# Attention over the batch: queries read from PSUM, output bias by TensorE, residual by DMA

## The edit

- The queries are no longer copied to SBUF. `ps_q` holds those of all 8 rows of a step in four banks of PSUM, and `products` reads them there; only keys and relative scores go to `kd`. TensorE makes the queries of the next step in pairs of rows, when the current step's products of both rows are done (`q_made`).
- To make room, `ps_x` and `ps_in` have half their banks: one buffer for the turned x, which shares a bank with the relative scores (also single), and two for keys and values. `ps_oT` and `ps_out` share a bank.
- The output bias is a column block of `bias_rows`, and each output row gets one more bf16 matmul.
- `res` is loaded with x by a DMA of its own, a second read of the same rows; GpSimd's `residual` is gone. The next load of x waits for the turned rows alone.

```diff
@@ -1104,6 +1104,7 @@
     FD = 2 * C
     FK = FD + H * REL
     F = FK + C
+    KR = FK - C
     R0 = L_CLIP - (S1 - 1)
     LAG = 1
     HC = P // D
@@ -1127,15 +1128,14 @@
         wi = m.sb("wi", [P, CC, F])
         wo = m.sb("wo", [P, CC, C])
         rel_bd = m.sb("rel_bd", [P, HC, REL])
-        bias_in = m.sb("bias_in", [1, F])
-        bias_rest = m.sb("bias_rest", [1, F])
-        bias_part = m.sb("bias_part", [1, SPLITS, F], BF16)
-        bias_rows = m.sb("bias_rows", [P, F], BF16)
+        bias_in = m.sb("bias_in", [1, F + C])
+        bias_rest = m.sb("bias_rest", [1, F + C])
+        bias_part = m.sb("bias_part", [1, SPLITS, F + C], BF16)
+        bias_rows = m.sb("bias_rows", [P, F + C], BF16)
         bias_q = m.sb("bias_q", [P, CC])
-        bias_out = m.sb("bias_out", [P, C])
         xin = [m.sb(f"xin{u}", [P, S1, C]) for u in range(2)]
         xT = [m.sb(f"xT{u}", [P, S1, CC, P]) for u in range(2)]
-        qkd = [m.sb(f"qkd{u}", [P, S1, FK]) for u in range(2)]
+        kd = [m.sb(f"kd{u}", [P, S1, KR]) for u in range(2)]
         v = [m.sb(f"v{u}", [P, S1, C]) for u in range(2)]
         prod = [m.sb(f"prod{u}", [P, S1, H, D]) for u in range(2)]
         sc = m.sb("sc", [P, S1, S1, H])
@@ -1150,15 +1150,19 @@
         neg_rstd, offset = m.sb("neg_rstd", [P, S1]), m.sb("offset", [P, S1])
         power, eps, minus = m.sb("power", [P, S1]), m.sb("eps", [P, S1]), m.sb("minus", [P, S1])
         beat = m.sb("beat", [P, 1])
-        ps_x = m.ps("ps_x", [P, 2, HALF])
-        ps_in = m.ps("ps_in", [P, 2, 2, HALF])
-        ps_oT = m.ps("ps_oT", [P, HALF])
-        ps_out = m.ps("ps_out", [P, HALF])
+        ps_q = m.ps("ps_q", [P, S1, C])
+        ps_xr = m.ps("ps_xr", [P, 2, C])
+        ps_x, ps_rel = ps_xr[:, 0, :], ps_xr[:, 1, :]
+        ps_in = m.ps("ps_in", [P, 2, HALF])
+        ps_oo = m.ps("ps_oo", [P, 2, C])
+        ps_oT, ps_out = ps_oo[:, 0, :], ps_oo[:, 1, :]
 
         const_in, preset = m.sem("const_in"), m.sem("preset")
         w_turned, w_set = m.sem("w_turned"), m.sem("w_set")
         x_in = m.sems("x_in", 2)
+        res_in = m.sems("res_in", 2)
         x_turned, xT_set = m.sem("x_turned"), m.sem("xT_set")
+        q_made = m.sem("q_made")
         in_made, in_set = m.sem("in_made"), m.sem("in_set")
         qk_set, sc_set = m.sem("qk_set"), m.sem("sc_set")
         soft = m.sem("soft")
...
@@ -1211,11 +1215,16 @@
             for part in empty:
                 sp.dma_start(part, zeros[:, :]).then_inc(zeros_out, 16)
 
+            def residual(s):
+                at_least(sp, y_out[s.slot], 16 * s.uses)
+                sp.dma_start(res[s.slot][:, :, :], xs[s.n]).then_inc(res_in[s.slot], 16)
+
             def body(s, first, _):
                 if not isinstance(s.n, int) or s.n >= 2:
                     store(s.plus(-2))
+                residual(s)
                 if not isinstance(s.n, int) or s.n + 2 < STEPS:
-                    sp.wait_ge(res_set, s.n + 1)
+                    sp.wait_ge(x_turned, S1 * (s.n + 1))
                     load(s.plus(2))
 
             steps(sp, body)
@@ -1248,13 +1257,6 @@
                 pool.wait_ge(rstd_set, 3 * s.n + 2)
                 pool.tensor_tensor(offset[:, :], mean[:, :, 0], neg_rstd[:, :], ALU.mult).then_inc(rstd_set, 1)
 
-            def residual(s):
-                pool.wait_ge(x_in[s.slot], 16 * (s.uses + 1))
-                pool.wait_ge(x_turned, S1 * (s.n + 1))
-                at_least(pool, y_out[s.slot], 16 * s.uses)
-                pool.tensor_tensor(res[s.slot][:, :, :], xin[s.slot][:, :, :],
-                                   bias_out[:, :].unsqueeze(1).to_broadcast([P, S1, C]), ALU.add).then_inc(res_set, 1)
-
             def weighted(s, t, k, summed):
 
                 if t == 0:
@@ -1273,13 +1275,9 @@
                     weighted(s, t, t, S1 * s.n + t - 1)
                     if t == 1 and not (isinstance(s.n, int) and s.n == 0):
                         scale(s.plus(-1))
-                    if t == 5:
-                        residual(s.plus(1))
 
             def body(s, first, more):
-                if first:
-                    residual(s)
-                else:
+                if not first:
                     outputs(s.plus(-1))
                 pool.wait_ge(soft, SOFT * s.n + SOFT)
                 pool.wait_ge(exp_done, s.n + 1)
@@ pe: turn, project and out @@
-            def turn(s, t):
-                at_least(pe, xT_set, S1 * s.n + t - 1)
+            def turn(s, t, event):
+                at_least(pe, xT_set, S1 * s.n + t)
+                at_least(pe, in_set, event)
                 if t == 0:
                     pe.wait_ge(x_in[s.slot], 16 * (s.uses + 1))
                 for c in range(CC):
-                    mm = pe.transpose(ps_x[:, t % 2, c * P:(c + 1) * P], xin[s.slot][:, t, c * P:(c + 1) * P], ident[:, :])
+                    mm = pe.transpose(ps_x[:, c * P:(c + 1) * P], xin[s.slot][:, t, c * P:(c + 1) * P], ident[:, :])
                 mm.then_inc(x_turned, 1)
 
+            def fill(of, t, bank, f0, f1):
+                for c in range(CC):
+                    pe.matmul(bank, xT[of.slot][:, t, c, :], wi[:, c, f0:f1], start=(c == 0), stop=False)
+                return pe.matmul(bank, ones[:, :], bias_rows[:, f0:f1], start=False, stop=True)
+
             def project(event, t, s, values):
 
                 at_least(pe, in_set, event - 1)
-                jobs = []
                 if s is not None:
                     pe.wait_ge(xT_set, S1 * s.n + t + 1)
-                    jobs += [(s, 0, 0, FD), (s, 1, FD, FK)]
+                    if values is None and t == 0:
+                        pe.wait_ge(rows_in, 16 * SPLITS)
+                    mm = fill(s, t, ps_in[:, t % 2, 0:C], C, FD)
                 if values is not None:
-                    jobs += [(values, 1, FK, F)]
-                for of, half, f0, f1 in jobs:
-                    bank = ps_in[:, t % 2, half, f0 - half * FD:f1 - half * FD]
-                    for c in range(CC):
-                        pe.matmul(bank, xT[of.slot][:, t, c, :], wi[:, c, f0:f1], start=(c == 0), stop=False)
-                    if values is None and t == 0 and half == 0:
-                        pe.wait_ge(rows_in, 16 * SPLITS)
-                    mm = pe.matmul(bank, ones[:, :], bias_rows[:, f0:f1], start=False, stop=True)
+                    mm = fill(values, t, ps_in[:, t % 2, C:2 * C], FK, F)
+                if s is not None:
+                    if t + 1 < S1:
+                        pe.wait_ge(xT_set, S1 * s.n + t + 2)
+                    at_least(pe, in_set, event)
+                    mm = fill(s, t, ps_rel[:, 0:FK - FD], FD, FK)
                 mm.then_inc(in_made, 1)
+                if s is not None and t % 2 == 1:
+                    if values is not None:
+                        pe.wait_ge(qk_set, S1 * values.n + t + 1)
+                    for tt in (t - 1, t):
+                        mm = fill(s, tt, ps_q[:, tt, :], 0, C)
+                        mm.then_inc(q_made, 1)
 
             def out(s, t):
                 pe.wait_ge(o_set, S1 * s.n + t + 1)
-                at_least(pe, oT_set, S1 * s.n + t)
+                at_least(pe, h_set, S1 * s.n + t)
                 for c in range(CC):
                     mm = pe.transpose(ps_oT[:, c * P:(c + 1) * P], o[t % 2][:, c * P:(c + 1) * P], ident[:, :])
                 mm.then_inc(o_turned, 1)
                 pe.wait_ge(oT_set, S1 * s.n + t + 1)
-                at_least(pe, h_set, S1 * s.n + t)
                 for c in range(CC):
-                    mm = pe.matmul(ps_out[:, 0:C], oT[t % 2][:, c, :], wo[:, c, :], start=(c == 0), stop=(c == CC - 1))
+                    pe.matmul(ps_out[:, :], oT[t % 2][:, c, :], wo[:, c, :], start=(c == 0), stop=False)
+                mm = pe.matmul(ps_out[:, :], ones[:, :], bias_rows[:, F:F + C], start=False, stop=True)
                 mm.then_inc(out_made, 1)
 
             def inputs(s, values, before):
                 event = S1 * (0 if values is None else values.n + 1)
                 if s is not None:
-                    turn(s, 0)
+                    turn(s, 0, event)
                 for t in range(S1):
                     if s is not None and t + 1 < S1:
-                        turn(s, t + 1)
+                        turn(s, t + 1, event + t)
                     project(event + t, t, s, values)
                     if before is not None and t >= LAG:
                         out(before, t - LAG)
@@ -1411,12 +1420,12 @@
                     if s is not None:
                         if t == 0:
                             at_least(act, soft, SOFT * (s.n - 1))
-                        act.activation(qkd[s.slot][:, t, 0:FD], ps_in[:, t % 2, 0, 0:FD], ACT.Copy)
-                        copy = act.activation(qkd[s.slot][:, t, FD:FK], ps_in[:, t % 2, 1, 0:FK - FD], ACT.Copy)
+                        act.activation(kd[s.slot][:, t, 0:C], ps_in[:, t % 2, 0:C], ACT.Copy)
```

(40 more changed lines are left out.)

## The program it belongs to

```python
def _L1_attn_ref(query, in_proj_weight, in_proj_bias, rel_pos_keys, out_w, out_b):
    t, b, e = query.shape                      # 8, 1024, 256
    qkv = jnp.einsum('tbe,fe->tbf', query, in_proj_weight) + in_proj_bias
    q, k, v = jnp.split(qkv, 3, axis=-1)
    q = q * scaling
    ...
    dist = jnp.clip(r[None, :] - r[:, None], -L, L) + L
    rel_k = rel_pos_keys[dist][:, :, :D]
    scores = jnp.einsum('btd,bsd->bts', q, k) + jnp.einsum('btd,tsd->bts', q, rel_k)
    probs = jax.nn.softmax(scores, axis=-1)
    attn = jnp.einsum('bts,bsd->btd', probs, v)
    attn = attn.transpose(1, 0, 2).reshape(t, b, e)
    return jnp.einsum('tbe,oe->tbo', attn, out_w) + out_b

x = _layernorm(x + _L1_attn_ref(x, ...))
```

## The kernel as it stood

| | us |
|---|---|
| median of 3 runs | 3234.46 |
| lowest, highest | 3232.21, 3234.68 |
| the profiled execution, its own time | 3247.88 |
| its span in the trace | 3246.5 |
| the stage of the change, first ScalarE copy to last statistic of VectorE | about 1683 to 2393 |

### Its profile

One profiled execution on the slowest core, in us unless ns is written; L12 is line 12 of the kernel. 1 busy time (PEld: TensorE's weight loads), 2 busy tenths in 40 slices (PEclk: granted clock), 3 DMA queues, 4 the chain that ended last, 5 costly groups with the idle time before them and its releaser, 6 DMA issues. The chain is left out here.

```text
span 3246.5 us, 47980 instructions
## 1 busy us (share of the span) xinstructions
PE 2462.8 (76%) x13304; PEld 1390.5 (43%) x13304; DVE 2294.1 (71%) x3855; ACT 1196.0 (37%) x2079; POOL 1721.7 (53%) x2154
## 2 busy tenths in 40 slices
PE   7885899999999999588857666665358775679644
PEld 4553344444444443366634333333235553566322
DVE  6775787877877886165627999999959998224535
ACT  2322266666666667355522122222111110341103
POOL 6776233333333434233312999999924776237772
PEclk9897799999999999799979888887558887789777
DMA  4554433333333331222222000000023322884214
GB/s 142 165 174 161 101 106 104 92 100 104 103 92 105 105 100 46 71 83 91 78 94 84 13 26 26 26 26 13 13 80 103 119 69 73 286 299 136 69 45 156
DMA packets 286912, 315.09 MB, mean 97 GB/s; under 512 B 56594, under 2 KB 234375, under 8 KB 284676
## 3 DMA queue, kind: packets, MB, share of 16 engines
q1 hardware_dynamic: 265476, 278.78, 27.8%
q0 software_dynamic: 21248, 33.95, 3.4%
HBM read 213.68 MB, written 122.69 MB: 104 GB/s over the span
## 5 line engine op out<-in xcount | busy, mean ns | idle before, releaser
L729 DVE TENSOR_REDUCE att_neg<-att_ps_ring 128x1 f32<-128x512 f32 (+3 forms) x1216 | 745.6, 655 | 196.7 <-PE att_ps_ring L631 160.6
L698 ACT ACTIVATE att_probs<-att_ps_t 128x1024 f32<-128x1024 f32 (+3 forms) x768 | 582.5, 808 | 372.7 <-PE att_ps_t L648 367.9
L628 PE MATMUL att_ps_ring<-att_K,att_Q 96*128 96x512 bf16 (+3 forms) x1536 | 458.8, 341 | 29.9 <-DMA att_V<-v_aug 29.0
L648 PE MATMUL att_ps_t<-att_Q,att_K 99*128 99x512 bf16 (+3 forms) x1536 | 360.3, 330 | 23.3 <-issue 14.0
L662 PE MATMUL att_ps_o<-att_probs,att_V 128*32 128x512 f32 (+3 forms) x3072 | 332.3, 505 | 1.7 <-POOL att_probs L605 1.0
L604 POOL TENSOR_TENSOR att_beat<-att_idle 128x1 f32<-128x1 f32 x512 | 100.5, 196 | 420.0 <-ACT att_probs L698 419.3
L628 PEld LDWEIGHTS att_ps_ring<-att_K,att_Q 96*128 96x128 bf16 x1536 | 146.7, 99 | 340.2 <-DVE att_neg L729 226.1
L1340 PE MATMUL ax_ps_in<-ax_wi,ax_xT 128*128 128x512 f32 (+2 forms) x768 | 275.4, 489 | 11.5 <-ACT ax_xT L1400 11.2
L1264 POOL TENSOR_TENSOR ax_pv<-ax_v,ax_pr 128x2048 f32<-128x2048 f32 x60 | 271.9, 4532 | 1.2 <-POOL ax_pr L1286 0.3
L1471 DVE TENSOR_TENSOR ax_prod<-ax_qkd 128x2048 f32<-128x2048 f32 x64 | 226.6, 3550 | 30.9 <-ACT ax_qkd L1415 29.4
L1743 POOL DMA_INDIRECT slots_x<-rt_to_send,rt_to_slot x160 | 190.9, 1193 | 50.2 <-issue 50.2
(11 more groups left out here) (240 smaller groups left out, 4628.4 us busy)
## 6 DMA issues: line engine op xcount, KB each, us to landing
q_parts<-qkv_parts SPq DMA_DIRECT2D x64, 384.0 KB, 3.6
att_Q<-q_parts SPq DMA_DIRECT2D x192, 128.0 KB, 2.7
att_K<-q_parts SPq DMA_DIRECT2D x192, 128.0 KB, 2.7
v_aug<-qkv_va SPq DMA_DIRECT2D x16, 1024.0 KB, 6.6
att_V<-v_aug SPq DMA_DIRECT2D x32, 512.0 KB, 4.7
att_inv_wide<-inv_d SPq DMA_DIRECT2D x32, 512.0 KB
ex_wgu<-fn_expert_gate_up_w_dram SPq DMA_DIRECT2D x64, 256.0 KB, 3.9
qkv_xin<-in_L_attn_x_dram SPq DMA_DIRECT2D x16, 512.0 KB, 6.5
```

The lines of the kernel that those rows point to most:

```text
L628: mm = pe.matmul(bank[:, at * w:(at + 1) * w], Q[s.slot][0:KROWS, j, i * P:(i + 1) * P], K[s.slot][0:KROWS, j, HALF * c:HALF * c + w], sta ...
L648: mm = pe.matmul(ps_t[:, hp, x, 0:w], K[s.slot][0:KROWS + SPLITS, j, kt * P:(kt + 1) * P], Q[s.slot][0:KROWS + SPLITS, j, q0:q0 + w], star ...
L698: act.activation(probs[:, a % BUFS, 2 * hp:2 * hp + 2, 0:w], ps_t[:, hp, :, 0:w], ACT.Exp, scale=SCALE).then_inc(exp_done, 1)
L729: dve.tensor_reduce(neg[:, c, :].rearrange("p (j i) -> p j i", i=KT)[:, heads.start:heads.stop, i], bank[:, 0:len(heads) * w].rearrange("p ...
```

## Measured

Change in run time: -3.2%.

| | before | after |
|---|---|---|
| median of 4 runs, us | 3234.57 | 3131.98 |
| lowest to highest, us | 3232.21 to 3235.46 | 3124.93 to 3139.16 |
| span of the profiled execution, us | 3246.5 | 3128.1 |
| the stage in the trace, us | 710.4 | 607.2 |

The kernel is faster by 3.2%: the ratio of the times is 0.9677, with a 95% interval of 0.966 to 0.9695, or 102.6 us by the medians. The spans differ by 118 us, but 12.9 us of that lie ahead of the stage: its first ScalarE copy starts at 1682.54 before and at 1669.68 after, in phases that are the same in both, and 2.4 us behind it. The stage itself is 103.1 us shorter. On the page of the kernel before, the run of nines of VectorE and GpSimd stands in slices 23 to 29; the whole stage goes from slice 21 to slice 30.

What follows compares the result with a forecast made beforehand. VectorE and GpSimd together were taken to bound the kernel, hindering each other. Seven steps' 110 us, less 14 for stalls and 7 for first projections, left about 89 us gained: 3145 us predicted, between 3115 and 3185.

Steps and rivals of the forecast that it cites:

- The mechanism: VectorE's products: two-operand SBUF instructions and GpSimd's exclude each other; with queries in PSUM, products fall from about 3.77 to 2.29 us.
- The sum of a middle step: VectorE and GpSimd: products save 11.8 us, the 3.94 us wait ends; step falls 15.7 to 66 us, seven give 110.
- Two us a step, 14 in all, off for stalls and a slower PSUM read: Middle steps: 2 us a step, 14 in all, taken off the 110 us gain for stalls and slower PSUM reads.
- the forecast gain of 89 us: Whole kernel: 110 us from seven steps, less 14 for stalls and 7 for first projections, leaves about 89 us.
- TensorE busy about 56 us of a step: TensorE, with added query and bias matmuls: busy about 56 of 66 us a step, from 51.6 of 81.75; close, not above.
- Seven us once for the first projections: Start of the stage: 7 us lost once for the first projections, on which VectorE waits.
- The rival: TensorE, waiting in order for products, ScalarE's copies and output rows, needs over 83 us a step; near 3250 us; chance 0.04.

## Looking back

### Why the prediction was right

The main cause, measured: VectorE's products of queries and keys no longer exclude GpSimd's instructions, since one operand comes from PSUM. The products fell from 3.77 to 2.28 us on average, and the middle step from 81.75 to 66.39 us. When only the queries were copied to SBUF again and the rest of the change kept, the products took 3.71 us, the step 77.0 us and the kernel 3215.06 us (0.9925 of the kernel before), against 3131.98 us (0.9677) with the queries in PSUM.

**The mechanism: two-operand instructions on SBUF exclude each other, and queries in PSUM end that, as an add that reads PSUM stayed at 0.41 us.** Right, and the kernel before shows how it works, in two neighbouring instructions of VectorE and two of GpSimd (timelines: start, us, instruction):

```profile
1885.57 3.79 DVE L1471 TENSOR_TENSOR ax_prod<-ax_qkd 128x2048 f32<-128x2048 f32 x1
1889.29 2.27 DVE L1479 TENSOR_REDUCE ax_sc<-ax_prod 128x128 f32<-128x2048 f32 x1
```

```profile
1884.86 2.35 POOL L1267 TENSOR_TENSOR ax_pv<-ax_pv 128x1024 f32<-128x1024 f32 x1
1887.18 5.73 POOL L1264 TENSOR_TENSOR ax_pv<-ax_v,ax_pr 128x2048 f32<-128x2048 f32 x1
```

The product starts at 1885.57 while GpSimd's half-sum runs until 1887.21. It ends at 1889.36, 2.15 us behind the half-sum, where it takes 2.29 us alone. The multiply, whose row starts at 1887.18, waits out the product and then takes its own 3.68 us: 1889.36 + 3.68 = 1893.04, and it ends at 1892.91. So neither is slowed while it works; they take turns, an instruction at a time. The reduce, with one operand, runs over the multiply at its full 2.27 us. The Trainium skill's page SBUF — State Buffer, in the section "SBUF: two separate sides", says that of a VectorE instruction with two SBUF inputs and a GpSimd instruction that reads SBUF, the first to start holds the shared port pair to its end and the other blocks. With that the trace agrees, to 0.15 us in the four rows above.

**The sum of a middle step: eight products at 2.29 us and the wait of 3.94 us gone, so a step of 66 us bounded by VectorE, and 110 us in seven steps.** Right. From the second step's first product to the tail, the seven steps took 572.4 us before (1769.40 to 2341.81) and 462.9 us after (1761.95 to 2224.86), 109.5 us less. The 103.1 us of the whole stage are these, less 5.2 us ahead of the first product, 0.2 us in the first step and 1.0 us in the tail. Most of GpSimd's lead comes from the exclusion too, not from the residual sum that it lost: with the PSUM queries alone and the sum kept, the step was 67.4 us; with the sum moved to DMA and TensorE and the products still reading SBUF, 77.2 us. The two parts overlap, 14.4 and 4.6 us a step alone and 15.4 together, since more time for GpSimd gains little once it is ahead.

**Two us a step, 14 in all, off for stalls and a slower PSUM read.** This term was wrong, and it is the main reason why the forecast gain of 89 us fell short of the measured 102.6. The step came out at 66.39 us, 0.3 above the 66.05 of the working without the term. A product with its queries in PSUM takes 2.28 us, no more than 2.29 from SBUF alone, and VectorE's only wait for TensorE in a step is at most 0.84 us. What is left of the exclusion in this step is the add of the relative scores, with both operands in SBUF: 3.36 us beside GpSimd, and 1.92 us alone.

```profile
1752.97 1.92 DVE L1497 TENSOR_TENSOR ax_sc<-ax_sc,ax_kd 128x1024 f32<-128x1024 f32 x1
...
1878.26 3.36 DVE L1497 TENSOR_TENSOR ax_sc<-ax_sc,ax_kd 128x1024 f32<-128x1024 f32 x1
```

It cost little against the forecast, as it took 3.17 us in the step of the kernel before, from which the 66 us were worked out.

**TensorE busy about 56 us of a step.** Too high: 50.23 us. Its work grew (237 matmul records in a step for 186), yet the busy time fell from 51.64 us. The granted clock of the step is 0.89 after and 0.81 before. TensorE was busy 63% of the step before (51.64 of 81.75) and 76% after (50.23 of 66.39), and had the 2.4 GHz level for more of it; the term was reckoned at the clock of the slower step. That the higher clock is what absorbed the added matmuls was not tested apart.

**Seven us once for the first projections.** Close: the way to the first product grew by 5.2 us. One half, 2.6 us, lies ahead of the first row's copy. TensorE now stands still for 6.13 us before it makes anything of that row, until the DMA of the bias rows has landed; before, the first matmuls of the row were made ahead of that wait, and 4.18 us of it were left (the first row is of the kernel before, the second of the kernel after):

```profile
1697.82 0.61 PE L1343 MATMUL ax_ps_in<-ax_bias_rows,ax_ones 128*128 128x512 bf16 x1 [4.18 <-DMA ax_bias_rows<-ax_bias_part]
...
1685.87 2.05 PE L1329 MATMUL ax_ps_in<-ax_wi,ax_xT 128*128 128x256 f32 x4 [6.13 <-DMA ax_bias_rows<-ax_bias_part]
```

The other half, 2.7 us, lies between the first row's copy and the first product. TensorE, with its added query matmuls, was busy 0.7 us longer in it; it was idle for 0.5 us of it before and for 2.4 us after, which fits the single bank, for which TensorE and ScalarE take turns (windows of the kernel before and of the kernel after: length; busy us of TensorE, its weight loads, VectorE, ScalarE and GpSimd; granted clock; DMA share; GB/s):

```profile
1700.26:1723.99 23.73, 23.24 (x86) 13.55 (x84) 0.00 (x0) 8.56 (x23) 4.51 (x1) 0.94 0.83 318
1689.97:1716.36 26.39, 23.95 (x117) 19.09 (x118) 0.01 (x1) 7.47 (x22) 0.00 (x0) 0.90 0.90 332
```

No run took either half away by itself.

The rival, a TensorE that needs over 83 us a step with its in-order waits, did not come about: the step took 66.39 us, TensorE was busy for 50.23 us of it, and VectorE waited for it only 0.84 us. How much the double load of x costs by itself was not measured apart; with the PSUM queries in place, the kernel with DMA and bias matmul took 0.9677 of the kernel before (0.966 to 0.9695) and the one with GpSimd's sum 0.971 (0.9694 to 0.9727). The intervals just meet, but the stage took 607.2 us against 613.5, so the two seem to cost less than they free.

### What to carry to other kernels

Where VectorE and GpSimd are both near full, compare each two-operand instruction's time in company with its time alone: an excess that equals the rest of the other's instruction speaks for turns. The busy share does not tell it, as the time in line counts as busy: VectorE was 94% busy before, and some 12 of its 77 us in a step were spent in line. Moving one operand to PSUM ended the turns for both engines here, at no cost in the instruction itself. Look for an instruction in the same trace that already has the wanted operands and see whether it is slowed; that is a measurement before the change is made. Work taken off GpSimd is worth only the waits of VectorE that it ends: 4.6 us a step here while the two took turns, 1.0 us once they did not; and an experiment that alters values must be judged by its own stage where later phases depend on the data.

### What the runs showed of the hardware that was not expected

A tiny GpSimd instruction waits out a whole turn as well: the product of 8 elements per partition that makes `ax_neg_rstd` took 2.08 us before, where a product of VectorE ran from 1870.40 to 1872.67, and 0.20 us after.

```profile
1870.67 2.08 POOL L1247 TENSOR_TENSOR ax_neg_rstd<-ax_rstd,ax_minus 128x8 f32<-128x8 f32 x1
```

```profile
1840.39 0.20 POOL L1256 TENSOR_TENSOR ax_neg_rstd<-ax_rstd,ax_minus 128x8 f32<-128x8 f32 x1
```

And a PSUM operand cost a long VectorE instruction nothing: 2.29 us with both operands in SBUF (the product at 1730.79 us of the kernel before) and 2.29 us with one in PSUM (the one at 1723.17 us of the kernel after), both with GpSimd idle. The Trainium skill's page VectorE: DVE Perf Modes, in its section on the TRN2 errata, gives PSUM sources a fixed part of 120 cycles and SBUF sources 58; an estimate from these at 0.96 GHz is 65 ns more for each instruction. The two rows do not show it for an instruction of 2048 elements with one operand of each kind, and here the measurement decides.
